# Local attention's last three steps: the last unit's normalisations and values ahead of final norms and an older unit's products

**Profile.** How to read it: one execution, slowest core, us unless ns; L and a number is a source line. 1 busy time by engine, 2 the same in 40 slices (tenths; PEclk the granted TensorE clock), 3 DMA queues, 4 the chain that set the end, 5 groups by cost and what they waited for, 6 DMA issues and landing times. The chain is left out here.

```text
span 836.0 us, 23783 instructions
## 1 busy us (share of the span) xinstructions
PE 708.7 (85%) x7870; PEld 525.4 (63%) x7870; DVE 667.5 (80%) x1987; ACT 582.1 (70%) x1750; POOL 497.8 (60%) x554
## 2 busy tenths in 40 slices
PE   4899999999999852888276668999999999999783
PEld 3667667666668842888154336667776676776663
DVE  6788888888885866455378789999999999999674
ACT  3688888889880100667044367999999999999751
POOL 4655545555553587232776587877777777777411
PEclk9999999999999975799588989999999999999998
DMA  8464444444420075333110000000000000000010
GB/s 214 149 217 170 172 172 172 172 164 175 167 98 2 14 232 183 90 109 94 46 39 25 1 18 17 15 15 15 16 15 15 14 15 15 15 15 15 14 33 25
DMA packets 64578, 66.04 MB, mean 79 GB/s; under 512 B 13787, under 2 KB 51278, under 8 KB 64334
## 3 DMA queue, kind: packets, MB, share of 16 engines
q1 hardware_dynamic: 62414, 60.36, 22.7%
q0 software_dynamic: 2048, 4.20, 1.6%
HBM read 17.55 MB, written 23.00 MB: 49 GB/s over the span
## 5 line engine op out<-in xcount | busy, mean ns | idle before, releaser
L714 POOL TENSOR_TENSOR scratch<-scratch 128x256 f32<-128x256 f32 (+1 forms) x128 | 105.9, 828 | 109.2 <-DVE scratch L1758 109.2
L936 ACT ACTIVATE scratch<-psum,scratch 128x256 f32<-128x256 f32 x256 | 117.6, 480 | 3.6 <-DVE scratch L1776 3.6
L1090 ACT ACTIVATE scratch<-psum,scratch 128x128 f32<-128x128 f32 x256 | 115.8, 496 | 2.5 <-DVE scratch L2108 2.3
L842 POOL TENSOR_TENSOR scratch<-scratch,mhalf 128x16 f32<-128x16 f32 x32 | 93.6, 2925 | 0.0
L832 POOL TENSOR_TENSOR big<-big 128x512 f32<-128x512 f32 x64 | 80.9, 1273 | 3.1 <-DVE big L2082 3.1
L864 POOL TENSOR_TENSOR scratch<-scratch 128x512 f32<-128x512 f32 x32 | 33.3, 1041 | 53.6 <-DVE scratch L2116 53.6
L1090 ACT ACTIVATION_READ_ACCUMULATOR scratch<-psum,scratch 128x1 f32 x256 | 62.2, 243 | 0.0
L1214 PE MATMUL psum<-scratch 128*64 128x256 f32 x480 | 62.0, 379 | 0.0
L1769 DVE TENSOR_TENSOR psum<-psum,causal 128x512 f32<-128x512 f32 x64 | 44.8, 699 | 20.6 <-PE psum L1238 20.3
L1238 PE MATMUL psum<-scratch 64*128 64x128 f32 (+1 forms) x512 | 59.4, 350 | 0.0
L1264 PE MATMUL psum<-scratch 128*64 128x256 f32 (+1 forms) x512 | 55.7, 338 | 2.2 <-DVE scratch L1764 2.2
(11 more groups left out here) (286 smaller groups left out, 2130.8 us busy)
## 6 DMA issues: line engine op xcount, KB each, us to landing
routed_in<-zfill SPq DMA_DIRECT2D x64, 256.0 KB, 2.3
scratch<-w_qkv SPq DMA_DIRECT2D x60, 193.0 KB, 2.2
scratch<-xT SPq DMA_DIRECT2D x60, 128.0 KB, 2.1
big<-big SPq DMA_DIRECT2D x32, 128.0 KB, 2.3
scratch<-routed_in SPq DMA_DIRECT2D x47, 64.0 KB, 1.8
routed_out<-scratch SPq DMA_DIRECT2D x23, 128.0 KB, 1.8
big<-in_L_ffn_W SPq DMA_DIRECT2D x1, 2048.0 KB, 9.0
stream<-in_L_attn_resid_pre SPq DMA_DIRECT2D x4, 256.0 KB, 3.6
```

What stands on the lines that cost most here:

```text
L714: pool.tensor_tensor(y, y, rs[s][:, t, :].unsqueeze(2).to_broadcast([P, 2, n]), ALU.mult).then_inc(b_p, 1)
L842: pool.tensor_tensor(o, ss[:, :, j * H1:(j + 1) * H1], half, ALU.pow).then_inc((f_rq, f_rk)[j], 1)
L936: last = act.activation(pr[s][:, t, h, :], scores_of(s)[:, h, t * S:(t + 1) * S], ACT.Exp, bias=nb[s][:, 2 * t + h:2 * t + h + 1], accum_o ...
L1090: last = act.activation(p1[a][:, h, t, :], bank(SCORES[a][h])[:, t * P:(t + 1) * P], ACT.Exp, bias=nb1[a][:, h, t:t + 1], scale=rq8[m % 2] ...
```

**Starting point.**

| what | number |
|---|---|
| time, median of 3 runs | 839.86 us (838.63 to 840.56) |
| the profiled execution's own time | 839.0 us |
| its span in the trace | 836.0 us |
| busy: TensorE, VectorE, ScalarE, GpSimd | 708.7, 667.5, 582.1, 497.8 us |
| VectorE's last `neg_max` of unit 15 ends | 797.40 us |
| GpSimd's power for the last part of the norm | 829.45 us, 1.01 us long |
| last instruction of VectorE starts | 830.49 us |

**Computes.**

```python
def _layer(x, wqkv, qs, ksc, wo, lg, lb, w1, b1, w2, b2):
    h = shift_token(x)
    q, k, v = jnp.split(h @ wqkv, 3, axis=-1)          # 8 heads of 64
    q = l2norm(q) * qs;  k = l2norm(k) * ksc
    q, k = rotary_xpos(q, k)
    o = local_attention(q, k, v)                       # windows of 64, softmax over this one and the one before
    x = x + o @ wo                                     # residual_mid
    h = shift_token(x)
    h = layernorm(h) * lg + lb                         # stats_mid, normed_mid
    a, g = jnp.split(h @ w1 + b1, 2, axis=-1)          # hidden
    return x + (a * gelu(g)) @ w2 + b2                 # gate, ffn_out, residual_out

# x has 8 batches x 256 rows x 128; two such layers, then the last norm
y = x
for l in range(2):
    y = _layer(y, ...)
x = _layernorm(x + y, axis=-1)                         # finish, finish_apply
```

**Patch.** In step 17 (`UNITS + 1`) TensorE's down product of unit 13 (`ffn_out`) moves from ahead of unit 15's values to behind its attention output, and the first hidden product of unit 14 moves ahead of that output. On VectorE, step 16 no longer ends with `finish_apply(0)` and `finish(1)`: they stand in step 17 ahead of unit 13's `residual_out`. Step 17's third normalisation of unit 15 goes ahead of unit 14's `residual_mid`. `finish_apply(1)` and `finish(2)` move from the end of step 17 into step 18, the first ahead of `normed_mid(15)`, the second behind `gate(14)`; in step 18 `normed_mid(15)` now precedes `gate(14)`, and a `drain` opens the step. `finish(0)`, `finish(3)` and `finish(4)` keep their places.

```diff
--- before.py
+++ after.py
@@ -1674,15 +1674,21 @@
                 scores1(n - 1, 1)
                 turn_normed(n - 3)
                 scores1(n - 1, 0)
-                ffn_out(n - 4)
+                if n != UNITS + 1:
+                    ffn_out(n - 4)
                 project1(n + 1, 0)
                 values1(n - 2, 0)
                 scores1(n - 1, 3)
                 values1(n - 2, 1)
                 project1(n + 1, 1)
                 scores1(n - 1, 2)
+                if n == UNITS + 1:
+                    hidden(n - 3, 1)
                 attn_out(n - 2)
-                hidden(n - 3, 1)
+                if n == UNITS + 1:
+                    ffn_out(n - 4)
+                else:
+                    hidden(n - 3, 1)
                 shift_mid(n - 2)
                 project_v(n, 1)
                 hidden(n - 3, 0)
@@ -2200,12 +2206,23 @@
             def step(n):
                 normalise1(n - 2, 0)
                 normalise1(n - 2, 3)
+                if n == UNITS + 1:
+                    normalise1(n - 2, 2)
+                if n == UNITS + 2:
+                    dve.drain()
                 residual_mid(n - 3)
                 rotate(n, 1)
                 stats_mid(n - 3)
-                normalise1(n - 2, 2)
+                if n != UNITS + 1:
+                    normalise1(n - 2, 2)
+                if n == UNITS + 2:
+                    finish_apply(1)
+                    normed_mid(n - 3)
                 gate(n - 4)
-                normed_mid(n - 3)
+                if n == UNITS + 2:
+                    finish(2)
+                else:
+                    normed_mid(n - 3)
                 probs_out(n - 2, 0)
                 rotate(n, 2)
                 norm_floor(n, 1)
@@ -2214,6 +2231,9 @@
                 neg_max(n - 1, 1)
                 neg_max(n - 1, 0)
                 rotate(n, 3)
+                if n == UNITS + 1:
+                    finish_apply(0)
+                    finish(1)
                 if n == UNITS + 3:
                     finish_apply(3)
                 residual_out(n - 4)
@@ -2222,11 +2242,13 @@
                 neg_max(n - 1, 3)
                 rotate(n + 1, 0)
                 neg_max(n - 1, 2)
-                if n > UNITS - 1 and n < UNITS + 3:
-                    finish_apply(n - UNITS)
-                for e in ENDS_AFTER.get(n, ()):
-                    finish(e)
+                if n == UNITS - 1:
+                    finish(0)
+                if n == UNITS + 2:
+                    finish_apply(2)
+                    finish(3)
                 if n == UNITS + 3:
+                    finish(4)
                     finish_apply(4)
 
             run_batches(batch, 2)
```

**Predicted.** The end is set by a chain hopping between VectorE and TensorE in the last unit. Step 18 adds 4.2 less 1.9, so 2.3 us, less about 0.4 for its earlier start: 1.9 us later, 841.8 us, range 840.0 to 843.4.

**Outcome.** New time over old: 1.0043, so close to no change.

The changed kernel takes 843.71 us (median of 22 runs, 839.17 to 845.08), the kernel before 839.22 us (median of 22, 837.38 to 841.06). The ratio is 1.0043, 95% interval 1.0033 to 1.0053: 0.0043 x 839.22 = 3.6 us slower, between 2.8 and 4.4. The two medians lie further apart, 4.5 us, because the changed kernel's runs fall into two groups, seven from 839.17 to 841.88 us and fifteen from 843.15 to 845.08, and its median lies in the upper one. The profiled execution of the changed kernel took 841.88 us, its span is 840.1 us: it belongs to the lower group, 1.8 us under the median.

A forecast was written before the change was run, and what follows sets the result against it.

The forecast's parts named there:

- the sum: Steps 16 to 18: 4.2 less 1.9 is 2.3 us later, less about 0.4, so the end comes 1.9 us later.
- unit 14's residual 0.7 us forward: Step 17, VectorE: with the norm parts moved away, unit 14's residual starts near 801.0 instead of 801.70, 0.7 us won.
- attention's output would end 1.5 us earlier: Step 17, TensorE: with unit 13's down product gone from ahead of unit 15's values, attention's output ends some 1.5 us earlier.
- give back about 1.4 us: Step 17: unit 13's product and residual now come ahead of unit 15's residual, which returns about 1.4 us.
- 2.3 us of delay: Step 18, VectorE: 4.2 us of added apply, statistics and waiting, less 1.87 us of former idle, is 2.3 us later.
- waiting for GpSimd's power: Step 18: VectorE waits about 0.7 us more for GpSimd's root, behind norm 2's statistics.
- an earlier start of that step: Start of step 18: unit 15's statistics end 0.1 to 0.7 us earlier, taken off as about 0.4 us.
- The named way to the other side: Step 17: the window copy lands at once, the values gain another 2 us, step 18 absorbs its extra work; 839.5 us, faster 0.07.

**Why the prediction was right, and where a term was off.**

The prediction was 841.8 us, 1.9 us slower, from a sum over the last three steps, with a range of 840.0 to 843.4. The changed median, 843.71 us, lies 0.3 us past that range; the ratio of all runs applied to the median beside it gives 842.8 us, inside. As a difference, 3.6 us was measured where 1.9 was forecast, so the size is nearly double. Direction and mechanism held, and in the traces the stretch from the last unit's last scores to VectorE's last row (the tail) grew by 2.1 and 2.4 us, within half a microsecond of the sum. Times below count from the last small product of the last unit's `neg_max`.

**Main cause.** The last gate, which starts the last unit's down product, came 2.1 us later, because in the last but one step VectorE got one apply of the final norm and the statistics of its part 2, 3.4 us of work, into a list that had 1.87 us of idle time. It started 9.59 us behind the last unit's statistics instead of 7.44, in both traces of the changed kernel and at full TensorE clock (9.58 with unread products, fillers, in TensorE's gaps, which kept it at 1.00). With part 2's statistics (2.1 us) left out as well the distance was 8.38 us. In the kernel before, leaving out the same statistics changed nothing (7.45 us, tail 33.25 against 33.26 us): there they stood where VectorE waited for attention's output. Work that was free in one place costs 1.2 us of the last gate in the other, even with a product delayed by the fillers. What makes up the rest of the 2.15 us was not tested. The moved apply, 1.11 us long, is the nearest candidate; another is that the unit before the last now has its gate behind the last unit's normalised rows, so that its down product started 3.41 us behind the last unit's statistics instead of 2.85.

**What should have paid for it, and did not.** The prediction said that moving two parts of the norm away would bring unit 14's residual 0.7 us forward; it came 0.77 us earlier (3.70 against 4.47 us). It said that attention's output would end 1.5 us earlier, thanks to the older unit's down product leaving its place and to VectorE's moves; it ended 1.38 us earlier (15.49 against 16.87 us). It said that putting the older unit's down product behind that output would give back about 1.4 us, because VectorE's list keeps the older unit's residual ahead of the last unit's. With TensorE's list alone put back, the last unit's statistics came 1.32 us earlier, at 18.27 instead of 19.59 us. And moving the product had won nothing: the values started at 10.19 us with the move and at 10.67 without it, but attention's output ended at 15.49 and 15.50, since a hidden product now went ahead of it. So what was won there came from VectorE's moves alone; that the forecast's 1.5 us, which counted on the product too, nearly came out is luck.

**The sum.** The last unit's statistics came 0.06 us earlier and the last gate's distance behind them is 2.15 us longer, so the last gate is 2.1 us later (29.18 against 27.09). VectorE's last row is 2.1 and 2.4 us later in the two traces; the 0.3 between them is the last down product, which took 1.88 us in one trace and 1.57 in the other. The prediction put 2.3 us of delay into the last but one step; it was 2.15, with 0.80 us of waiting for GpSimd's power where about 0.7 was forecast. It took off about 0.4 us for an earlier start of that step; that was 0.06. The two errors partly cancel.

**The step that was mis-sized.** The start of that step was put 0.1 to 0.7 us earlier and taken as about 0.4; it was 0.06. The named way to the other side, a window copy that lands at once, did not come: the values waited 1.27 us for the copy.

**What stays open.** The ratio gives 3.6 us (2.8 to 4.4), the tail 2.1 to 2.4. Between 0.4 and 2.3 us are not placed, and the first trace of the changed kernel is of an execution 1.8 us under the median. A half clock in the last steps cost 0 in one trace of the changed kernel and 0.3 us in the other, but about 0.9 and 1.0 us of the last gate with TensorE's list alone put back and with part 2's statistics left out, so it may cost time in runs that were not traced. The one instruction that the change adds, a drain on VectorE, gave a ratio of 0.9998 when it alone was put into the kernel before, with an interval of 0.2% to either side, so a cost of it cannot be excluded. The tail itself began between 797 and 808 us in the ten traces, whatever the kernel, so one trace of each cannot show a difference ahead of it. And the cause above is shown in traces, not in times: without part 2's statistics the ratio was 1.0035 instead of 1.0033 (with fillers) and 1.0028 (without), while with TensorE's list alone put back it was 1.0007 (0.9986 to 1.0027). By the times alone TensorE's new order could be the larger part of the 3.6 us.

**What to carry to other kernels.**

Work on an engine that is free in one step need not be free in the next: before moving it, sum the engine's list between the last input it waits for and the operation that releases the next engine, and compare that with its idle time there. When two engines each work a fixed list, a swap on one has to be matched on the other: a product moved behind attention's output holds up the last unit's residual for as long as the older unit's residual, which needs that product, stands first. It also looks better to put the operation that starts another engine (here the last gate) ahead of the one that only feeds a store; no run here tried that.

**What the runs showed of the hardware that I had not expected.**

TensorE's granted clock fell from 1.00 to 0.50, the lower of its two levels (1.2 and 2.4 GHz), in the middle of the last steps in three traces: in the second trace of the changed kernel, with TensorE's list alone put back, and in the changed kernel without part 2's statistics. Each time TensorE had been idle for 1.93 us and had then worked 0.44 to 0.47 of the next 1.22 us. In the last of them it fell once more, ahead of the values, behind 2.45 us of idle. In the latter two, twelve small products took 2.90 us at 0.50 against 1.58 at 1.00. The first trace of the changed kernel has the same idle stretch, 1.92 us, and the same gap behind it, and there the clock stayed at 1.00 until the last down product (0.80 in the mean). So the same work met either level. With 2.31 us of idle and unbroken work behind it, in the kernel before, it did not fall in any of three traces. With unread products in the gaps the clock stayed at 1.00 in both traces of the changed kernel that had them, with and without part 2's statistics. The Trainium skill, "TensorE: Matmul & The Clock Gate", section "What's actually happening", says that the array's clock passes a gate that follows how busy the array has recently been; the traces with unread products (1.00) and without (0.50 in three of four) agree with that direction.

The change also puts the copy of the window's values on the path: the values now wait for it, before they waited for the down product ahead of them. The DMA view gives queue, KB each and us to landing. For the changed kernel and then for the one with unread products in TensorE's gaps, around that copy:

```profile
big<-big SPq DMA_DIRECT2D x1, 128.0 KB, 2.3
```

```profile
q8 instruction: 1, 0.02, 0.9%
...
big<-big SPq DMA_DIRECT2D x1, 128.0 KB, 3.5
```

The copy took 2.3 us there and 3.5 here, also 3.4 and 3.3 in the two kernels with part 2's statistics left out of the changed one, and each time the values came 1.0 to 1.2 us later. In those three the view lists one block of 0.02 MB on an instruction queue right ahead of the copy's packets or with the first of them; in both traces of the changed kernel, and with TensorE's list put back, such a block came behind the copy, and the copy took 2.2 or 2.3 us. Of the copy's 80 packets 75 moved in the first 2.0 us behind its issue in the late cases too; the last five came one after another over the next 0.7 to 1.1 us. The core has 16 DMA engines, so five packets are one engine's even share, which would fit an engine that the block held. The Trainium skill, "Runtime: NRT & Kernel Launch", section "Instruction fetch mechanics", says that engines refill their instructions in blocks of 16 KiB by DMA, which agrees with the block's size. That the block delays the copy is only argued from their order in time: no run moved one without the other.
